# A four-layer graph network in one kernel: the attention layer's first tiles beside the layer before it, and denominators moved between column strips

## The chip, the cores and the metric

The kernel runs on one core of one Trainium2 chip. The metric is the device time of one execution in microseconds (us), as the median of several runs. Five engines work side by side, each through its own instruction stream in order: TensorE (PE, matrix products; its weight loads are PEld), VectorE (DVE), ScalarE (ACT), GpSimd (POOL) and SyncE (SP, which issues most DMAs). They wait for each other only at semaphores. Everything is fp32.

## The reference

There are 4096 nodes with 128 features and a dense weighted adjacency `adj` (4096 x 4096) of which most entries are zero. Four layers follow each other, each added to its input and normalised over the features:

```python
x = _layernorm(x + _L0_gnn_ref(...))   # relu((D^-1 A') x W^T + b)
x = _layernorm(x + _L1_gnn_ref(...))   # agg = adj @ x; message; GRU cell
x = _layernorm(x + _L2_gnn_ref(...))   # attention over adj, 4 heads of 32 features
x = _layernorm(x + _L3_gnn_ref(...))   # S @ (x W + B), S = exp(-(1/dist - 1/mu)^2 / 2 sigma^2) where dist < 0.5
```

The layer that matters here is the third (`L2`, the attention):

```python
C = alpha_src[None, :, :] + alpha_dst[:, None, :]
tau = adj_t * jnp.exp(jnp.maximum(0.2 * C, C))
tau_sum = jnp.sum(tau, axis=1, keepdims=True)
z = jnp.einsum('mnh,nhf->mhf', adj_t * (tau / tau_sum), h_prime)
```

## The kernel before

**Tiling.** The 4096 target nodes are cut into 8 chunks (`NCH`) of 512 columns, the 4096 source nodes into 32 tiles (`NT`) of 128. A 1 MB block of four tiles is loaded at a time into a ring of four slots. Each layer runs over 8 chunks of 32 tiles; the tail of a chunk (normalising, transposing, projecting) runs beside the products of the next chunk. Only the last chunk of a layer has no next chunk of the same layer beside it.

**The end of the second layer (L1).** After the last products of chunk 7, TensorE makes message and gate products (`l1_message`, `l1_products`), transposes the residual, transposes the normalised result and multiplies it with the attention weights (`l1_attend`, L559 to L565), which gives the 128 head features and 8 logits of chunk 7 in banks 1 and 2 of PSUM. ScalarE exponentiates the logits into `en`, `wn`, `vm` (`l1_exp`, L926), and VectorE scales the head features into `gat` (`l1_attend`, L1348). Meanwhile ScalarE still computes the stored "sense" matrix of the fourth layer for chunk 7 (`kept_sense(7, 3)`) and stores it by DMA. These four buffers lie in the same memory (`work`) as the tiles `tau` and `tau2` of the attention layer.

**The start of the attention layer (L2).** VectorE waits for its own `l1_attend(7)`, then builds all small weight columns (`l2_weights`, L1512 to L1545: `wd_h`, `wd_m`, `wd_a`, `wgx`, `wg`, `neg_h`, `wg_h`, and zeroed banks 5 and 7), waits for the four stores of the sense matrix and starts its tile loop. ScalarE waits for `gat` and copies the live rows of the four heads to banks 0 to 3 (`l2_live`, L998). The two GpSimd steps at this place are `l1_keep_x` for all eight chunks in a loop (L423 to L427) and then `square`.

**One tile of the attention layer.** VectorE makes four products `tau` (L1496), one per head. GpSimd multiplies two or three heads of it with the adjacency tile (`tau2`, L437), ScalarE squares the adjacency tile (`a_sq`, L1053) and the one or two masked heads (L1058, L1061). TensorE then makes three groups:

- `l2_den` (L652 to L663): the denominators, one product for each head, into bank 5;
- `l2_low_sums` (L665 to L692): three products for the masked heads into bank 7, and one into rows 96 to 98 of bank 5;
- `l2_num` (L694 to L711) of the tile before: the numerators, one product for each head, into bank 4.

Each product has at most 32 weight columns, so it takes one of four strips of the array: strip 0 writes PSUM rows 0 to 31, strip 1 rows 32 to 63, strip 2 rows 64 to 95 and strip 3 rows 96 to 127. A group of four products on the four strips is called a round here. Head 3 is masked in every tile; head 2 is masked in the odd tiles and in four even ones, `EXTRA = (4, 12, 20, 28)`. An `EXTRA` tile has two more products (L687 on strip 2, L688 on strip 3). A product of fp32 shows as two passes in the trace.

**Full-width products.** In chunks 1 to 7 the tail of the chunk before is in between: `l2_tail_low` after tile 2, `l2_tail_numerators` after tile 6, `l2_transpose` after tile 16 and `l2_project` after tile 18 (L713 to L729). They use all four strips. VectorE adds the bias to the projection at tile 20 (`l2_keep_h`, L1473), after a wait for it. In chunk 0 there is one small set of products on the four strips after tile 4 (`l2_transpose_v`), which ScalarE copies and stores before it goes on to tile 5 (`l2_keep_v`).

## Time and profile before

| | us |
|---|---|
| runs, median of 3 | 1584.54 (1582.51 to 1585.18) |
| profiled execution | 1582.04 |
| its span, first to last instruction | 1579.9 |
| PE busy | 1509.4 (96%) |
| VectorE busy | 1403.5 (89%) |
| ScalarE busy | 1048.5 (66%) |
| GpSimd busy | 851.4 (54%) |

The span is 2.1 us shorter than the execution's time. The attention layer lasts from 596 to about 1330 us of the span and is where three engines are nearly always busy. In a timeline line the first number is the start in us from the span's beginning, the second the time it lasts; `L1496` is the line of the kernel; what follows the operation is output <- inputs with their shape; `x4` is the number of instructions merged in the line; a bracket gives the idle time ahead of it and who ended it. `work` is the memory of `tau` and `tau2`, `ps` is PSUM, `wp` holds `wg`, `attd` holds `neg_h`, `t` is `t1` or `wg_h`. Times of a single operation overlap its neighbours, so what an operation costs its engine is read from start to start.

### The profile page before, as it was taken

How to read it: one execution, taken by the hardware profiler on the slowest of the kernel's cores; microseconds unless marked ns; L12 is line 12 of the kernel's file. 1: busy time of each engine (PE TensorE's matmuls, PEld its weight loads, DVE VectorE, ACT ScalarE, POOL GpSimd, SP SyncE). 2: the span in 40 equal slices, each digit the busy share in tenths (PEclk: the TensorE clock that was granted, in tenths of full speed). 3: DMA queues.
4: the chain of work that ended last, by engine and by line, in shares of the span. 5: the costliest groups of instructions: out<-in, count | busy, mean ns of one | idle time of the engine just before them, and what ended most of it. 6: DMA issues, size and time to landing. Idle time of an engine off the chain costs nothing.

```text
span 1579.9 us, 23684 instructions
## 1 busy us (share of the span) xinstructions
PE 1509.4 (96%) x8582; PEld 604.0 (38%) x8582; DVE 1403.5 (89%) x2039; ACT 1048.5 (66%) x1286; POOL 851.4 (54%) x303
## 2 busy tenths in 40 slices
PE   8999999899999968999999999999999999899997
PEld 3544454344444432333333333333333333444443
DVE  4777678899999979999999999999999999799894
ACT  2344445999999975555656565665656566988883
POOL 2443442011111118999999999999999996000000
PEclk9999999999999988999999999999999999999999
DMA  9878888888888851432332333223233225688871
GB/s 366 337 277 329 316 305 321 313 326 319 319 319 319 321 211 56 124 107 92 108 107 107 107 107 102 89 104 113 102 107 107 81 97 218 262 303 305 308 297 46
DMA packets 48858, 326.11 MB, mean 206 GB/s; under 512 B 5249, under 2 KB 5378, under 8 KB 10626
## 3 DMA queue, kind: packets, MB, share of 16 engines
q1 hardware_dynamic: 42576, 281.23, 49.0%
q10 hardware_dynamic: 6194, 43.61, 7.0%
q8 instruction: 67, 1.10, 0.3%
q14 instruction: 21, 0.17, 0.0%
HBM read 280.71 MB, written 44.11 MB: 206 GB/s over the span
## 4 chain that ended last, share of the span: by engine, by line
PE 68%; DVE 13%; ACT 12%; issue 4%; DMA 2%; POOL 0%; ACTq 0%; DVEq 0%; SPq 0%
PE ps L474 15%; PE ps L710 15%; PE ps L660 11%; PE ps L673 11%; PE ps L753 6%; ACT work L883 3%; DVE work L1569 2%; DVE ring L1568 2%; ACT work L887 2%; PE ps L690 2%; PE ps L661 1%; ACT work L877 1%; DVE work L1369 1%; DMA ring<-in_adjT_dram 1%; PE ps L662 1%
## 5 line engine op out<-in xcount | busy, mean ns | idle before, releaser
L437 POOL TENSOR_TENSOR work<-work,ring 128x1024 f32<-128x1024 f32 (+1 forms) x256 | 708.2, 2818 | 34.7 <-DVE work L1496 32.8
L1496 DVE SCALAR_TENSOR_TENSOR work<-ps,wn,ring 128x512 f32<-128x512 f32 x1024 | 677.6, 746 | 3.0 <-issue 1.9
L710 PE MATMUL ps<-work,gat 128*32 128x512 f32 x1216 | 301.6, 593 | 0.0
L660 PE MATMUL ps<-work,en 128*1 128x512 f32 x1024 | 265.4, 594 | 9.8 <-DVE work L1496 9.8
L673 PE MATMUL ps<-work,gat 128*32 128x512 f32 x512 | 262.5, 594 | 7.3 <-ACT work L1061 7.3
L661 PE MATMUL ps<-work,wd_h 128*2 128x512 f32 x512 | 262.5, 594 | 0.0
L662 PE MATMUL ps<-work,wd_m 128*3 128x512 f32 x512 | 262.5, 594 | 0.0
L690 PE MATMUL ps<-ring,wd_a 128*3 128x512 f32 x512 | 262.3, 594 | 0.0
L710 PE MATMUL ps<-work,wp 128*32 128x512 f32 x512 | 261.3, 592 | 0.0
L474 PE MATMUL ps<-ring,xb 128*128 128x512 f32 x512 | 234.4, 610 | 0.0
L753 PE MATMUL ps<-work,xt 128*128 128x512 f32 x512 | 226.8, 601 | 6.8 <-ACT work L1113 4.4
L474 PE MATMUL ps<-ring,xa 128*128 128x512 f32 x512 | 227.1, 599 | 5.2 <-DMA ring<-in_adjT_dram 5.2
L425 POOL TENSOR_TENSOR xa<-stage,bc 128x512 f32 x8 | 38.9, 4858 | 288.2 <-DVE stage L1230 288.2
L1058 ACT ACTIVATE work<-work 128x512 f32<-128x512 f32 x256 | 158.9, 621 | 36.7 <-DVE work L1496 35.1
L753 PEld LDWEIGHTS ps<-work,xt 128*128 128x128 f32 x512 | 97.2, 193 | 128.6 <-issue 115.6
L474 PEld LDWEIGHTS ps<-ring,xb 128*128 128x128 f32 x512 | 99.0, 197 | 117.2 <-issue 117.2
L1053 ACT ACTIVATE t<-ring 128x512 f32<-128x512 f32 x128 | 80.7, 630 | 94.4 <-PE ps L710 94.4
L474 PEld LDWEIGHTS ps<-ring,xa 128*128 128x128 f32 x512 | 96.3, 192 | 119.8 <-issue 115.2
L677 PE MATMUL ps<-work,attd 128*32 128x512 f32 x256 | 130.9, 593 | 0.0
L710 PE MATMUL ps<-work,t 128*32 128x512 f32 x256 | 130.7, 592 | 0.0
L710 PEld LDWEIGHTS ps<-work,gat 128*32 128x32 f32 x1216 | 67.8, 110 | 120.3 <-issue 112.2
L673 PEld LDWEIGHTS ps<-work,gat 128*32 128x32 f32 x512 | 53.5, 110 | 138.5 <-issue 104.0
(240 smaller groups left out, 2878.8 us busy)
## 6 DMA issues: line engine op xcount, KB each, us to landing
ring<-in_adjT_dram SPq DMA_DIRECT2D x152, 1024.0 KB, 6.9
ring<-in_adj_dram SPq DMA_DIRECT2D x64, 1024.0 KB, 4.9
s_kept<-work ACTq DMA_DIRECT2D x40, 1024.0 KB, 7.3
work<-s_kept SPq DMA_DIRECT2D x40, 1024.0 KB, 5.0
vnext<-v_rows SPq DMA_DIRECT2D x7, 1024.0 KB, 9.7
out_dram<-stage SPq DMA_DIRECT2D x8, 256.0 KB, 5.5
xt<-in_x_T_dram ACTq DMA_DIRECT2D x1, 1536.0 KB, 7.3
xa<-in_x_nat_dram SPq DMA_DIRECT2D x1, 1024.0 KB, 12.4
```

The costliest lines, as they stand in the source:

```text
L437: nc.gpsimd.tensor_tensor(tau2[:, nt % NTAU, 0:k, :], tau[:, nt % NTAU, 0:k, :], a.unsqueeze(1).broadcast_to([P, k, CH]), ALU.mult).then_i ...
L474: last = mm(to, x[:, jt * P:(jt + 1) * P], ring[:, b % RING, t, :], start=(jt == 0), stop=(jt == NT - 1))
L660: mm(bank[5][h * FO:h * FO + 1, :], en[:, nt, h:h + 1], tau[:, slot, h, :], **flags)
L661: mm(bank[5][HALF * FO:HALF * FO + 2, :], wd_h[:, nt, :], tau[:, slot, HALF, :], **flags)
L662: mm(bank[5][MASKED * FO:MASKED * FO + 3, :], wd_m[:, nt, :], tau[:, slot, MASKED, :], start=(nt == 0), stop=False).then_inc(l2_den_read, 1)
L673: mm(bank[7][0:FO, :], g_m, tau2[:, slot, MASKED, :], **flags)
L677: mm(bank[7][2 * FO:3 * FO, :], neg_h[:, nt // 2 * FO:(nt // 2 + 1) * FO], tau2[:, slot, HALF, :], start=False, stop=(nt == NT - 1))
L690: last = mm(bank[5][MASKED * FO:MASKED * FO + 3, :], wd_a[:, nt, :], a, start=False, stop=(nt == NT - 1))
L710: last = mm(bank[4][h * FO:(h + 1) * FO, :], g, tau2[:, slot, h, :], **flags)
L753: last = mm(sum_bank(c), xt[:, jt * P:(jt + 1) * P], inv[:, b, t * CH:(t + 1) * CH], start=(b == order[0] and t == 0), stop=(b == order[-1 ...
L1058: fn(tau2[:, slot, MASKED, :], tau[:, slot, MASKED, :], ACT.Square).then_inc(l2_c_sq, 1)
L1496: v.scalar_tensor_tensor(out=tau[:, nt % NTAU, h, :], in0=bank[h], scalar=wn[:, nt, h:h + 1], in1=a, op1=ALU.mult, op0=ALU.is_lt if h == M ...
```

## The change

- TensorE puts the head features of chunk 7 into banks 6 and 7 instead of 1 and 2.
- ScalarE fills banks 0 to 3 (`l2_live(0)`) ahead of `l1_keep_xt(7)`, waiting only for chunk 6's `gat`, and moves the last `kept_square`, `kept_exp` and its store behind it.
- VectorE builds the columns of tiles 0 to 27 (`l2_columns`) between `kept_refine(7, 3)` and `l1_argument(7)`, the wide weights of these tiles (`l2_weights`) behind the last normalising, then makes `tau` of tiles 0 and 1, and only then scales chunk 7's head features, zeroes bank 7 and goes on with tile 2. The columns of tiles 28 to 31 come from ScalarE (two of them in `l1_exp`, six in `l2_late_constants` after tile 8).
- TensorE's low sums of tile 0 wait for the zeroed bank 7, its denominators of tile 28 for the late columns.
- GpSimd keeps chunk 7's `x` after its first square, and the engines wait for the sense matrix's store slot by slot.
- `EXTRA` becomes (2, 10, 18, 26). In tiles 10 and 26 (`MOVED`) the denominators of heads 2 and 3 go to strips 0 and 1, and the selection matrix `sel_d` (built once, before the second layer, with three more small VectorE operations) adds them up.
- `l2_keep_h` moves from tile 20 to tile 23.

```diff
@@ -37,10 +37,12 @@
 LN_EXP = "natural_log_exp_and_others"
 HEAD_ORDER = (3, 2, 1, 0)
...
+LATE = NT - TPC
 HALF = 2
 ODD = NT // 2
-EXTRA = (4, 12, 20, 28)
-PLAIN = ((2, NT, 4), (0, NT, 8))
+EXTRA = (2, 10, 18, 26)
+MOVED = EXTRA[1::2]
+PLAIN = ((0, NT, 4), (6, NT, 8))
...
+        def with_logits(t0, t1, last):
+
+            pair = ps[:, 6:8, 0:2 * (F + 2 * HEADS)] if last else ps[:, 1:3, 0:2 * (F + 2 * HEADS)]
+            return pair.rearrange("p b (t k) -> p b t k", t=2)[:, :, :, t0:t1]
...
+            with pool.Fori(0, NCH - 1) as c:
+                l1_keep_x(c)
+
...
+                    if first and nt < NTAU:
+                        pool.wait_ge(kp_out[nt], 16 * NCH)
-
-            for j in range(KEPT):
-                pool.wait_ge(kp_out[j], 16 * NCH)
+                    if first and nt == 0:
+                        l1_keep_x(NCH - 1)
+
...
+                to = (bank[6], bank[7]) if c == NCH - 1 else (bank[1], bank[2])
                 for t in range(TPC):
-                    last = mm(bank[1 + t // 2][:, t % 2 * wide:(t % 2 + 1) * wide],
+                    last = mm(to[t // 2][:, t % 2 * wide:(t % 2 + 1) * wide],
...
+                if not tail and nt == LATE:
+                    pe.wait_ge(l2_late, 1)
                 pe.wait_ge(l2_tau, (c * NT + (nt + 1)) * HEADS)
                 for h in range(HALF):
-                    mm(bank[5][h * FO:h * FO + 1, :], en[:, nt, h:h + 1], tau[:, slot, h, :], **flags)
+                    if nt == 0:
+                        mm(bank[5][h * FO:h * FO + 3, :], wd_z[:, h, :], tau[:, slot, h, :], **flags)
+                    else:
+                        mm(bank[5][h * FO:h * FO + 1, :], en[:, nt, h:h + 1], tau[:, slot, h, :], **flags)
+                if nt in MOVED:
+                    x = MOVED.index(nt)
+                    mm(bank[5][0:3, :], wd_s[:, x, 0, :], tau[:, slot, HALF, :], **flags)
+                    mm(bank[5][FO:FO + 3, :], wd_s[:, x, 1, :], tau[:, slot, MASKED, :], **flags)\
+                        .then_inc(l2_den_read, 1)
+                    return
                 mm(bank[5][HALF * FO:HALF * FO + 2, :], wd_h[:, nt, :], tau[:, slot, HALF, :], **flags)
                 mm(bank[5][MASKED * FO:MASKED * FO + 3, :], wd_m[:, nt, :], tau[:, slot, MASKED, :],
...
+                elif nt == 0:
+                    pe.wait_ge(l2_ready, 2)
...
-            pe.wait_ge(l2_consts, 1)
+            pe.wait_ge(l2_ready, 1)
...
+                last = c == NCH - 1
+                src, dst = with_logits(F, F + HEADS, last), with_logits(F + HEADS, F + 2 * HEADS, last)
+                if last:
+                    fn(wd_m[:, LATE:NT, 0:1].rearrange("p (b t) k -> p b t k", b=2),
+                    fn(wd_h[:, LATE + 1:NT:2, 0:1], with_logits(F + HALF, F + HALF + 1, True)[:, :, 1, :],
...
+            def l2_late_constants():
+                act.wait_ge(l1_g, NCH)
+                act.wait_ge(l1_exps, 3 * NCH + 2)
+                odd = gat[:, :].rearrange("p (t f) -> p t f", f=P)[:, LATE + 1:NT:2, HALF * FO:(HALF + 1) * FO]
+                fn(neg_h.rearrange("p (t f) -> p t f", f=FO)[:, LATE // 2:, :], odd, ACT.Copy, scale=-1.0)\
+                    .then_inc(l2_late, 1)
...
             rstd_seed(NCH - 1, l1_var, l1_seed)
-            kept_sense(NCH - 1, 3)
-            kept_store(NCH - 1, 3)
-            l1_keep_xt(NCH - 1)
-            l1_exp(NCH - 1)
...
+                if first and nt < NTAU:
+                    act.wait_ge(kp_out[nt], 16 * NCH)
...
-
-            act.wait_ge(l1_g, NCH)
+                    if first and nt == 2 * TPB:
+                        l2_late_constants()
+
+            act.wait_ge(l1_g, NCH - 1)
             l2_live(0, first=True)
-            for j in range(KEPT):
-                act.wait_ge(kp_out[j], 16 * NCH)
+            l1_keep_xt(NCH - 1)
+            kept_square(NCH - 1, 3)
+            l1_exp(NCH - 1)
+            kept_exp(NCH - 1, 3)
+            kept_store(NCH - 1, 3)
...
-            def l1_attend(c):
-                dve.wait_ge(l1_exps, 3 * c + 3)
+            def l1_attend(c, final=False):
+                if final:
+                    for b in range(2):
+                        t = LATE + 2 * b
+                        v.tensor_tensor(wg.rearrange("p (t f) -> p t f", f=FO)[:, t:t + 2, :], heads[:, b, :, MASKED, :],
+                                        wd_m[:, t:t + 2, 0:1].broadcast_to([P, 2, FO]), ALU.mult).then_inc(l2_consts, 1)
+                        last = v.tensor_scalar(wg_h[:, t // 2 * FO:(t // 2 + 1) * FO], heads[:, b, 1, HALF, :],
+                                               wd_h[:, t + 1, 0:1], None, ALU.mult)
                 last.then_inc(l1_g, 1)
...
-            l1_chunk(NCH, kept=False)
-            l1_attend(NCH - 1)
...
-                    if tail and nt == 20:
+                    if tail and nt == 23:
                         l2_keep_h(c - 1)
...
+            def l2_columns():
+
                 for a, b, d in PLAIN:
                     v.memset(wd_h[:, a:b:d, 1:2], 0.0).then_inc(l2_consts, 1)
-                    v.tensor_copy(wd_h[:, a:b:d, 0:1], en[:, a:b:d, HALF:HALF + 1]).then_inc(l2_consts, 1)
-                v.tensor_tensor(wd_h[:, 1:NT:2, 0:1], e_h, w_h, ALU.mult).then_inc(l2_consts, 1)
...
+                x, d = MOVED[0], MOVED[1] - MOVED[0]
+                e_s, w_s = en[:, x:MOVED[1] + 1:d, HALF:], wn[:, x:MOVED[1] + 1:d, HALF:]
+                v.memset(wd_s[:, :, :, 0:1], 0.0).then_inc(l2_consts, 1)
+                v.tensor_tensor(wd_s[:, :, :, 1], e_s, w_s, ALU.mult).then_inc(l2_consts, 1)
+                v.tensor_scalar(wd_s[:, :, :, 2], e_s, -1.0, None, ALU.mult).then_inc(l2_consts, 1)
...
+            def l2_weights():
+
+                x, d = EXTRA[0], EXTRA[1] - EXTRA[0]
+                g_x, w_x = heads[:, x:LATE:d, HALF * FO:(HALF + 1) * FO], wn[:, x:LATE:d, HALF:HALF + 1]
+                v.tensor_tensor(g_m[:, 0:LATE, :], heads[:, 0:LATE, MASKED * FO:], w_m.broadcast_to([P, LATE, FO]),
+                                ALU.mult).then_inc(l2_consts, 1)
+                v.tensor_tensor(g_h[:, 0:LATE // 2, :], odd, w_h.broadcast_to([P, LATE // 2, FO]), ALU.mult)\
+                    .then_inc(l2_consts, 1)
+                v.tensor_tensor(wgx[:, 0, :, :], g_x, w_x.broadcast_to([P, len(EXTRA), FO]), ALU.mult)\
+                    .then_inc(l2_consts, 1)
+                v.tensor_scalar(wgx[:, 1, :, :], g_x, -1.0, None, ALU.mult).then_inc(l2_consts, 1)
+                v.memset(bank[5], 0.0).then_inc(l2_ready, 1)
+            l1_attend(NCH - 2)
+            kept_refine(NCH - 1, 3)
+            l2_columns()
+            l1_argument(NCH - 1)
+            l1_residual(NCH - 1)
+            l1_variance(NCH - 1)
+            l1_finish(NCH - 1)
+            dve.wait_ge(l2_vnext, HEADS)
+            l2_weights()
+            l2_chunk(0, tail=False, first=True, end=2)
+            l1_attend(NCH - 1, final=True)
             dve.wait_ge(l1_g, NCH)
-            l2_weights()
-            for j in range(KEPT):
-                dve.wait_ge(kp_out[j], 16 * NCH)
-            l2_chunk(0, tail=False, first=True)
+            v.memset(bank[7], 0.0).then_inc(l2_ready, 1)
+            l2_chunk(0, tail=False, first=True, begin=2)
...
```

## Rows read from the trace of the kernel before

**Rows 1.** By stretch: PE, PEld, DVE, ACT, POOL busy (count), granted clock, DMA share, GB/s.

```profile
575.00:599.00 24.00, 8.66 (x28) 4.24 (x30) 15.99 (x69) 12.89 (x21) 1.72 (x2) 0.64 0.11 44
778.30:870.10 91.80, 90.90 (x820) 29.77 (x816) 89.42 (x149) 55.16 (x101) 88.64 (x33) 1.00 0.29 104
```

**Rows 2.** Waits of TensorE over the run: us in total, times, longest.

```profile
PE ps L673 <- ACT work L1061: 7.3, 8, 1.1
```

**Rows 3.** Timeline of VectorE, 568 to 680 us: start, us, operation [idle before].

```profile
568.58 2.29 DVE L1370 SCALAR_TENSOR_TENSOR work<-work 128x2048 f32<-128x2048 f32 x1
573.01 0.75 DVE L1324 SCALAR_TENSOR_TENSOR pre<-ps,cp,t 128x512 f32<-128x512 f32 x1 [2.14 <-ACT t L910]
...
582.43 1.37 DVE L1230 TENSOR_SCALAR stage<-ps,rs,nm 128x128 f32<-128x128 f32 x4
589.18 0.76 DVE L1354 TENSOR_TENSOR gat<-ps,en 128x256 f32<-128x256 f32 x2 [5.38 <-ACT vm L934]
589.99 0.16 DVE L1520 COPY wd_h<-en 128x8 f32<-128x8 f32 x1
...
592.68 0.48 DVE L1539 MEMSET ps<- 128x512 f32 x1
...
593.61 1.21 DVE L1541 TENSOR_TENSOR wp<-gat,wn 128x1024 f32<-128x1024 f32 x1
...
595.66 84.37 DVE L1496 SCALAR_TENSOR_TENSOR work<-ps,wn,ring 128x512 f32<-128x512 f32 x128
```

**Rows 4.** Timeline of ScalarE, 581 to 592 us.

```profile
581.52 1.99 ACT L883 ACTIVATE work<-work,sc 128x2048 f32<-128x2048 f32 x1
...
585.95 0.60 ACT L920 ACTIVATE xt<-ps 128x512 f32<-128x512 f32 x1 [0.40 <-ACT work L887]
...
589.97 2.15 ACT L1007 ACTIVATE ps<-vnext 128x512 f32<-128x512 f32 x4 [0.82 <-DVE gat L1354]
```

**Rows 5.** Timeline of TensorE, 586 to 605 us.

```profile
586.60 2.18 PE L563 MATMUL ps<-wp,xt 128*128 128x136 f32 x8 [2.08 <-ACT xt L920]
598.53 1.02 PE L660 MATMUL ps<-work,en 128*1 128x512 f32 x2 [9.75 <-DVE work L1496]
...
600.19 1.06 PE L673 MATMUL ps<-work,gat 128*32 128x512 f32 x1
...
604.68 0.60 PE L660 MATMUL ps<-work,en 128*1 128x512 f32 x2
```

**Rows 6.** Timeline of GpSimd, 558 to 612 us.

```profile
558.16 5.37 POOL L425 TENSOR_TENSOR xa<-stage,bc 128x512 f32 x1 [34.46 <-DVE stage L1230]
583.98 1.28 POOL L425 TENSOR_TENSOR xa<-stage,bc 128x512 f32 x1 [20.45 <-DVE stage L1230]
598.56 13.95 POOL L437 TENSOR_TENSOR work<-work,ring 128x1536 f32<-128x1536 f32 x5 [13.30 <-DVE work L1496]
```

**Rows 7.** The page's issues of the sensing stores: count, size, us to landing.

```profile
s_kept<-work ACTq DMA_DIRECT2D x4, 1024.0 KB, 4.9
```

**Rows 8.** Timeline of TensorE around tile 20 of a middle chunk.

```profile
837.81 0.59 PE L662 MATMUL ps<-work,wd_m 128*3 128x512 f32 x1
...
838.67 0.61 PE L688 MATMUL ps<-rows,gat 128*32 128x512 f32 x1
...
839.52 0.59 PE L687 MATMUL ps<-work,wd 128*32 128x512 f32 x1
...
841.26 0.59 PE L662 MATMUL ps<-work,wd_m 128*3 128x512 f32 x1
...
843.84 0.59 PE L662 MATMUL ps<-work,wd_m 128*3 128x512 f32 x1
```

**Rows 9.** Timeline of TensorE around the full-width transposes after tile 6.

```profile
892.15 0.59 PE L710 MATMUL ps<-work,t 128*32 128x512 f32 x1
...
892.70 0.66 PE L453 MATMUL ps<-ident,agg 128*128 128x128 f32 x4
```

**Rows 10.** Timeline of VectorE: the projection of the last chunk kept.

```profile
835.41 0.69 DVE L1475 TENSOR_TENSOR xt<-ps,bc 128x512 f32 x1 [1.77 <-PE ps L648]
```

More of the change, by code:

```diff
@@ L178, in gnn_layers_kernel @@
         wd_h = sb("wd_h", [P, NT, 2])
+        wd_z = sb("wd_z", [P, 2, 3])
+        wd_s = sb("wd_s", [P, len(MOVED), 2, 3])
         wd_m = sb("wd_m", [P, NT, 3])
@@ L421, in _, with l1_keep_x @@
                 add(rows[:, :], total[:, 0:CH], total[:, CH:2 * CH], ALU.add).then_inc(l0_fold, 1)
-            with pool.Fori(0, NCH) as c:
+            def l1_keep_x(c):
                 pool.wait_ge(l1_norm, c + 1)
@@ L433, in square @@
                     pool.wait_ge(l2_tau, (c * NT + (nt + 1)) * HEADS)
-                    if not (first and nt < NTAU):
+                    if first and nt < NTAU:
+                        pool.wait_ge(kp_out[nt], 16 * NCH)
+                    else:
                         pool.wait_ge(l2_mult, c * NT + (nt - NTAU + 1))
@@ L1067, in l2_chunk @@
                         l2_live(c + 1)
-                    l2_square_masked(c, nt)
+                    l2_square_masked(c, nt, first)
                     if tail and nt == 0:
@@ L1346, in l1_finish @@
                 normalise(bank[6], l1_norm)
-            def l1_attend(c):
-                dve.wait_ge(l1_exps, 3 * c + 3)
+            def l1_attend(c, final=False):
+                dve.wait_ge(l1_exps, 3 * c + (5 if final else 3))
                 es = en[:, bass.ds(c * TPC, TPC), :].rearrange("p (b t) h -> p b t h", b=2)
                 g = gat[:, chunk(c)].rearrange("p (b t h f) -> p b t h f", b=2, t=2, h=HEADS)
-                heads = with_logits(0, F).rearrange("p b t (h f) -> p b t h f", h=HEADS)
+                heads = with_logits(0, F, final).rearrange("p b t (h f) -> p b t h f", h=HEADS)
                 for b in range(2):
@@ L1400, in _ @@
             step(v.tensor_tensor(sel_n[:, FO:2 * FO], ident[:, FO:2 * FO], ident[:, 0:FO], ALU.subtract))
-            step(v.tensor_copy(sel_d[:, 0:HEADS], ident[:, 0:P:FO]))
+            step(v.tensor_copy(sel_d[:, 0:HALF], ident[:, 0:HALF * FO:FO]))
+            for h in range(HALF):
+                at = (HALF + h) * FO
+                step(v.tensor_tensor(sel_d[:, HALF + h:HALF + h + 1], ident[:, at:at + 1],
+                                     ident[:, h * FO + 1:h * FO + 2], ALU.add))
             step(v.memset(sel_d[:, HEADS:HEADS + HALF], 0.0))
-            step(v.tensor_tensor(sel_d[:, HEADS + HALF:HEADS + HALF + 1], ident[:, HALF * FO + 1:HALF * FO + 2],
+            then(v.tensor_tensor(sel_d[:, HEADS + HALF:HEADS + HALF + 1], ident[:, HALF * FO + 1:HALF * FO + 2],
                                  ident[:, MASKED * FO + 2:MASKED * FO + 3], ALU.add))
-            v.tensor_copy(sel_d[:, HEADS + MASKED:HEADS + MASKED + 1],
-                          ident[:, MASKED * FO + 1:MASKED * FO + 2]).then_inc(s_sel, 1)
+            step(v.tensor_tensor(sel_d[:, HEADS + HALF:HEADS + HALF + 1], sel_d[:, HEADS + HALF:HEADS + HALF + 1],
+                                 ident[:, 2:3], ALU.add))
+            v.tensor_tensor(sel_d[:, HEADS + MASKED:HEADS + MASKED + 1], ident[:, MASKED * FO + 1:MASKED * FO + 2],
+                            ident[:, FO + 2:FO + 3], ALU.add).then_inc(s_sel, 1)
             kept_cut(0, 0, fresh=True)
@@ L1477, in l2_keep_h, with l2_chunk @@
                     .then_inc(l2_h, 1)
-            def l2_chunk(c, tail, first=False):
-                for nt in range(NT):
+            def l2_chunk(c, tail, first=False, begin=0, end=NT):
+                for nt in range(begin, end):
                     if nt % TPB == 0:
@@ L1539, in l2_weights @@
[L1539 to L1545 removed]
+                    v.tensor_copy(wd_h[:, a:LATE:d, 0:1], en[:, a:LATE:d, HALF:HALF + 1]).then_inc(l2_consts, 1)
```

61 lines of the change are left out of this document (30 added, 31 removed).

## The prediction, made before the changed kernel ran

> **What bounds the kernel now.** I read the busy times by stretch first. From 778 to 870 us, one chunk of the attention layer, TensorE is busy 90.9 of 91.8 us, VectorE 89.4, GpSimd 88.6, at full granted clock; from 575 to 599 us, where the second layer ends and the attention layer begins, TensorE is busy 8.7 of 24 us at a granted clock of 0.64 [rows 1]. So there are two places to judge: a gap that occurs once, and a chunk that occurs eight times, in which TensorE is ahead of two others by 1.5 and 2.3 us. Then TensorE's waits: in a chunk the only one is for ScalarE's second masked square, 7.3 us in 8 times [rows 2]. In the middle chunk VectorE waits 1.77 us for the projection, but that costs nothing as long as TensorE is the slower one [rows 10]. The rest of the chunk is TensorE's rounds: an ordinary tile takes 2.58 us (841.26 to 843.84), three rounds of 0.86; tile 20, an EXTRA tile, takes 3.45, one round more [rows 8].
>
> The gap, read from the timelines: VectorE normalises until 583.80, idles until 589.18, scales chunk 7's features until about 589.95, builds columns and weights until 595.66, then makes tau at 84.37/128 = 0.659 us each without a break [rows 3]. TensorE's attention product ends at 588.78 and its first denominators start at 598.53 [rows 5]. VectorE's work is what ends last there; what it waited for before (589.18) is the logits, late because ScalarE squares and exponentiates the sense matrix from 581.52 and reaches the transposed x only at 585.95 [rows 4].
>
> **The change part by part. 1, the new start.**
>
> *Columns.* Between 589.99 and 592.68 VectorE issues 34 small operations, 0.079 us each [rows 3]. `l2_columns` has 22 such and one of 448 elements. The three wide ones (1024 + 512 + 512 elements) take 593.61 to 595.66, 1.0 ns an element, so it costs 0.45. In all 2.2 us, from 570.87 (568.58 + 2.29), where VectorE idles 2.14 us until 573.01 [rows 3]. The idle time hides it; the overshoot is 0.1, and 0 to 0.3 with the bounds of the small ones. I take 0.
>
> *ScalarE.* It is free at 581.5. `l2_live(0)` costs 2.15 [rows 4] and ends at 583.7, before VectorE's normalised chunk at 583.80, so it delays nothing. The transposes add 0.7 (estimate: the full-width transposes elsewhere last 0.66 [rows 9]); `l1_keep_xt` starts at 584.5 instead of 585.95 and ends at 585.1. TensorE's product of 2.18 [rows 5] ends at 587.3, the exponentials at about 587.9. The second half of the sense matrix is then done at 590, its store is issued, and with the median of 7.3 us [rows 7] it has landed at 597.6. Slot 3 is needed by the squares of tile 3, at 598.6 below: hidden by one us, and if it is late it delays tile 3 alone.
>
> *VectorE.* From 583.80: `l2_weights` now has 896 + 448 + 128 + 128 = 1600 elements, 1.6 us, plus 0.5 for the one memset and 0.3 for two more starts: 2.4, until 586.2. Tau of tiles 0 and 1: 8 x 0.66 = 5.3, until 591.5. The final `l1_attend`: 0.76 [rows 3], four small ones 0.3, a wait for itself 0.2, memset 0.5: until 593.3. Its exponentials were ready 3.6 us earlier. So tile 2 starts at 593.3 instead of 595.66 + 5.27 = 600.9, 7.6 earlier.
>
> *TensorE.* Denominators of tile 0 start when its tau is there, at 588.8, but now the low sums wait for bank 7, until 593.3; behind them in TensorE's queue are the denominators of tile 1 and all else. That wait takes the place of the removed one. Before, it was four rounds from the low sums of tile 0 (600.19) to the denominators of tile 2 (604.68): 4.49 us [rows 5], part of it at the low clock, where a round takes 1.66 (598.53 to 600.19) instead of 0.86. Before, one slow round had run directly ahead; now a stop of about 3 us lies between. I count one round more at the low clock: 4.49 + 0.80 = 5.3, so tile 2 starts at 598.6 instead of 604.68: **6.1 us saved**. The ends: all four at full clock 3.4 (8.0 saved), all four at the low clock 6.6 (4.8 saved). From tile 2 on TensorE is slower than VectorE's 2.64 us a tile only through its extra rounds, and starts 2.7 us behind tile 2's tau (593.3 + 2.6 = 595.9), so VectorE does not stop it.
>
> *GpSimd.* Five squares with twelve heads took 13.95, 1.16 a head [rows 6]. The first now starts at 588.8 and, with three heads, ends at 592.3. Then comes chunk 7's x. It took 1.28 us when VectorE was idle and 5.37 when VectorE ran wide products with both inputs in SBUF [rows 6]. Now VectorE makes tau beside it, with one input in PSUM, as it does beside the squares, which run at the 1.16 a head; nearest row 1.28, so it ends at 593.6, and squares of tile 1 at 595.9. The numerators of tile 1 want them after 600. I take 0, the other end is a rival below. The Trainium skill ("SBUF — State Buffer", section "Who interferes with whom") says that a VectorE instruction with at most one SBUF input, outside its two-port modes, doesn't contend with GpSimd; by that rule the 1.28 holds.
>
> **2, the strips.** The two extra products of an EXTRA tile are on strips 2 and 3. After tile 20, strips 0 and 1 run a round ahead of strips 2 and 3: at 838.67 L688 (strip 3) starts, 0.85 us ahead of L687 (strip 2), which is before it in the program [rows 8]. The strips keep that lead until something needs all four. At the transposes after tile 6 a pass of head 2's numerators (strip 2) at 892.15 has no partner on strips 0 and 1, and only then come the transposes at 892.70 [rows 9]: the lead is lost. So rounds are to be counted between full-width products. A MOVED tile puts one more round on strips 0 and 1 and none on 2 and 3.
>
> Chunks 1 to 7, extra rounds by segment, before: tiles 0 to 2: 0; 3 to 6: 1 (tile 4); 7 to 16: 1 (12); 17 and 18: 0; 19 to 31: 2 (20, 28). After: 1 (tile 2); 0; 1 (10, strips 0 and 1); 1 (18); 1 (26, strips 0 and 1). Four and four: **nothing saved in a steady chunk**, since no segment has a plain and a moved EXTRA tile together, and between 26 and the next chunk's 2 lie the copies of banks 5 and 4 and the wait on the square [rows 2]. What changes is chunk 0, which has no tail. Its stop after tile 4, where ScalarE copies and stores before tile 5, is a point at which all strips meet. Before: 4, then 12, 20, 28, four rounds. After: 2, then 10 and 26 on strips 0 and 1 and 18 on strips 2 and 3, which go together: three rounds. **0.9 us saved**, between 0 (no strip works ahead) and 1.7 (they don't meet after tile 4).
>
> `l2_keep_h` at tile 23: the 1.77 us wait of VectorE [rows 10] goes, seven times. TensorE is the bound, so this gives 0, and VectorE runs further ahead until the four tau slots stop it. Up to 1 us if VectorE's wait is what makes TensorE late somewhere. The projection comes one round later (tile 18 is EXTRA), still ahead of tile 23. ScalarE has one more square at tiles 2 and 18, 0.5 each, one less at 4 and 20. The six late constants sit beside tile 9, where ScalarE has over 1 us of idle time in each tile (it is busy 55.2 of 91.8 us [rows 1]). The three more operations for `sel_d` are beside the second layer's first block, 0.3 us on VectorE, taken at 0 and at most 0.3.
>
> **Sum:** 6.1 + 0.9 = 7.0 us, between 4.8 and 10.7. The profiled execution goes from 1582.0 to 1575.0, span 1579.9 to 1572.9. It is 2.5 us below the median of the runs, so the median goes from 1584.5 to **1577.5**. Everything behind the attention layer (loads and stores included) starts from its last products and shifts with it.
>
> **Rivals.** *A, strips block each other (slower).* In a MOVED tile two products follow each other on strip 0 and two on strip 1, ahead of the low sums. If TensorE doesn't issue past a product that waits for its strip, strips 2 and 3 stand still while strips 0 and 1 work, and the low sums behind them start a round late on top of the extra one: 16 moved tiles x 0.86 = 13.8 slower than my case, 1591. It decides from half a round a tile (6.9 us). Against it: L688 does start past the waiting L687, and an EXTRA tile costs one round, not two [rows 8]. For it: there the strips are ahead by one product, here it would take two. The Trainium skill says ("TensorE: Matmul & The Clock Gate", Part 3, "The mechanism") that matmuls start and end in strict program order; by that rule this rival is right, while the 0.85 us between L688 and L687 speaks against it.
>
> *B, the start is eaten up.* GpSimd's x takes the 5.37, 4.1 more, and GpSimd is busy 88.6 of 91.8 us [rows 1], so it never makes that up; or the clock stays low for all of the first rounds. The start then saves 3 to 4.5 instead of 6.1: 1580.
>
> *C, the moved tiles pay in each chunk.* If the copies at the chunk's start let the strips keep their lead, tile 26 and the next tile 2 go together: a round in each of seven chunks, 6.0 us, and 1571.5. Against it: the first denominators of a chunk wait for a copy that starts after the last low sums, and the wait of rows 2 follows.
>
> *D, the gap is hidden anyway:* if VectorE's or GpSimd's pace and not the start sets the end of chunk 0, nothing moves, 1584. Against it: both start 7.6 us and more earlier as well.
>
> **How the numbers follow.** My case 0.60 (own range 1574.5 to 1580), A 0.07, B 0.14, C 0.13, D 0.06. The range 1571 to 1583 holds my case, B and most of C. A measurement of this kernel can tell about 0.2%, 3.2 us: faster (under 1581.4) 0.84, within 0.08, slower 0.08.
>
> **What would show it.** In the profile after: `l2_live` ends before the last normalising; VectorE's first tau at about 586; TensorE's first denominators at 589, a wait for VectorE's memset until 593, denominators of tile 2 at 598.6; GpSimd's last x at 1.3 us; VectorE's wait at the projection gone; chunk length of 91.8 us the same. A chunk of 90.9 would be C, one of 93.5 A. The prediction is wrong if a chunk's length changes by more than 0.3 us or the denominators of tile 2 start later than 601.

## The result, and the profile after

The changed kernel takes 1576.32 us (median of 5 runs, 1574.4 to 1578.83) where the kernel before takes 1584.54 (1582.51 to 1586.48). The ratio is 0.9952, with a 95% interval of 0.9938 to 0.9965: 5.5 to 9.8 us less. The profiled execution took 1575.96, its span is 1574.2; before they were 1582.04 and 1579.9. Among all runs of this document, one execution of the kernel before (1780 us) and one of a later kernel (2648 us) ran at a much lower granted clock, and the ratios leave them out.

The two stretches of [rows 1] after the change (same columns; the second is one chunk, from the first full-width product of a tail to the next one):

```profile
575.00:599.00 24.00, 15.87 (x64) 5.59 (x66) 21.53 (x52) 17.25 (x31) 9.99 (x5) 0.66 0.11 45
781.07:872.87 91.80, 90.91 (x820) 29.70 (x816) 89.63 (x150) 53.25 (x100) 88.56 (x33) 1.00 0.31 104
```

TensorE is busy 15.9 of the 24 us where it was 8.7; VectorE is now busy in 21.5 of them. The chunk is what it was, 91.80 us with TensorE busy 90.91. So the gain has to come from the start.

VectorE's timeline, which answers to [rows 3]:

```profile
570.64 0.16 DVE L1577 COPY wd_h<-en 128x7 f32<-128x7 f32 x1
...
571.88 0.39 DVE L1599 TENSOR_SCALAR attd<-gat 128x448 f32<-128x448 f32 x1
572.86 0.75 DVE L1370 SCALAR_TENSOR_TENSOR pre<-ps,cp,t 128x512 f32<-128x512 f32 x1 [0.59 <-ACT t L935]
...
582.20 1.37 DVE L1276 TENSOR_SCALAR stage<-ps,rs,nm 128x128 f32<-128x128 f32 x4
...
585.94 5.28 DVE L1551 SCALAR_TENSOR_TENSOR work<-ps,wn,ring 128x512 f32<-128x512 f32 x8
```

The columns fill VectorE's old idle time: 570.64 to 572.27, and 0.59 us of the 2.14 idle are still left. Its first `tau` starts at 585.94, not at 595.66, and there is no stop of 5.38 us for the logits any more.

ScalarE, for [rows 4]: the live rows now come first, then the copy of the transposed x, and the exponentials follow TensorE's product at once.

```profile
581.52 2.15 ACT L1046 ACTIVATE ps<-vnext 128x512 f32<-128x512 f32 x4
584.31 0.60 ACT L945 ACTIVATE xt<-ps 128x512 f32<-128x512 f32 x1 [0.64 <-PE ps L464]
...
587.18 0.18 ACT L958 ACTIVATE en<-ps 128x16 f32<-128x16 f32 x1 [0.38 <-PE ps L575]
...
587.50 2.03 ACT L912 ACTIVATE work<-work,sc 128x2048 f32<-128x2048 f32 x1
589.56 0.33 ACTq L920 DMA_DIRECT2D s_kept<-work  x1
```

TensorE, for [rows 5] (L675 and L677 are the denominators of heads 0 and 1, L698 the first low sum):

```profile
584.96 2.18 PE L575 MATMUL ps<-wp,xt 128*128 128x136 f32 x8 [0.69 <-ACT xt L945]
588.73 1.02 PE L675 MATMUL ps<-work,wd_z 128*3 128x512 f32 x2 [1.58 <-DVE work L1551]
...
593.18 1.06 PE L698 MATMUL ps<-work,gat 128*32 128x512 f32 x1 [2.56 <-DVE ps L1626]
...
599.06 0.59 PE L677 MATMUL ps<-work,en 128*1 128x512 f32 x2
...
680.47 0.60 PE L675 MATMUL ps<-work,wd_z 128*3 128x512 f32 x2
```

The idle 9.75 us ahead of the first denominators [rows 5] have become 1.58, and in their place stands the new wait of the low sums for the zeroed bank 7, 2.56 us. The denominators of tile 2 start at 599.06 instead of 604.68: 5.62 us earlier. The last line is the first denominator of chunk 1. In the kernel before it came at 686.92, so the lead there is 6.45:

```profile
686.92 0.60 PE L660 MATMUL ps<-work,en 128*1 128x512 f32 x2
```

GpSimd, for [rows 6]: `x` of chunk 7 (L431) comes between two squares and takes 1.26 us.

```profile
588.66 3.46 POOL L448 TENSOR_TENSOR work<-work,ring 128x1536 f32<-128x1536 f32 x1 [25.29 <-DVE work L1551]
592.08 1.26 POOL L431 TENSOR_TENSOR xa<-stage,bc 128x512 f32<-128x512 f32 x1
```

The long waits in the attention layer, from the view of waits (who waited, for whom: us in total, times, longest). TensorE's wait for the square is to the tenth what it was [rows 2]. VectorE's wait for the projection [rows 10], which was 12.4 us in seven times, is gone; two others of 12.3 us together have come in its place, 9.7 us for ScalarE's live rows (L1046) at the turn of the chunk and 2.6 for TensorE: VectorE still waits, as it needs less time for a chunk than TensorE, only elsewhere.

```profile
PE ps L698 <- ACT work L1102: 7.3, 8, 1.1
...
DVE work L1551 <- ACT ps L1046: 9.7, 7, 2.0
DVE work L1551 <- PE ps L685: 2.6, 7, 0.4
```

### The profile page after: what moved, and what is told of

Its sections match the earlier page's. It is cut to its first block, busy times and chain, and to the rows that moved or that the text cites. A ratio compares the mean times of both kernels' runs of the same rounds, so it can differ in the third digit from the quotient of the medians.

```text
span 1574.2 us, 23690 instructions
## 1 busy us (share of the span) xinstructions
PE 1507.6 (96%) x8582; PEld 602.3 (38%) x8582; DVE 1404.5 (89%) x2036; ACT 1035.6 (66%) x1294; POOL 849.8 (54%) x303
## 4 chain that ended last, share of the span: by engine, by line
PE 67%; DVE 14%; ACT 13%; issue 5%; DMA 1%; POOL 0%; ACTq 0%; DVEq 0%; SPq 0%
PE ps L735 15%; PE ps L485 14%; PE ps L698 12%; PE ps L677 12%; PE ps L778 5%; ACT work L908 3%; DVE work L1645 2%; DVE ring L1644 2%; ACT work L912 2%; ACT work L902 1%; DVE work L1422 1%; DVE work L1423 1%; PE ps L464 1%; ACT work L1157 1%; DMA ring<-in_adjT_dram 1%
## 5 line engine op out<-in xcount | busy, mean ns | idle before, releaser
L698 PE MATMUL ps<-work,gat 128*32 128x512 f32 x512 | 263.3, 596 | 9.9 <-ACT work L1102 7.3
L735 PE MATMUL ps<-work,gat 128*32 128x512 f32 x1216 | 268.2, 592 | 0.0
L677 PE MATMUL ps<-work,en 128*1 128x512 f32 x992 | 256.9, 594 | 0.0
L685 PE MATMUL ps<-work,wd_m 128*3 128x512 f32 x480 | 246.8, 596 | 0.0
L684 PE MATMUL ps<-work,wd_h 128*2 128x512 f32 x480 | 246.8, 596 | 0.0
L431 POOL TENSOR_TENSOR xa<-stage,bc 128x512 f32 (+1 forms) x8 | 38.9, 4856 | 267.5 <-DVE stage L1276 267.5
L698 PEld LDWEIGHTS ps<-work,gat 128*32 128x32 f32 x512 | 55.7, 110 | 164.4 <-issue 135.0
```

The source lines that it names most:

```text
L677: mm(bank[5][h * FO:h * FO + 1, :], en[:, nt, h:h + 1], tau[:, slot, h, :], **flags)
L684: mm(bank[5][HALF * FO:HALF * FO + 2, :], wd_h[:, nt, :], tau[:, slot, HALF, :], **flags)
L685: mm(bank[5][MASKED * FO:MASKED * FO + 3, :], wd_m[:, nt, :], tau[:, slot, MASKED, :], start=(nt == 0), stop=False).then_inc(l2_den_read, 1)
L698: mm(bank[7][0:FO, :], g_m, tau2[:, slot, MASKED, :], **flags)
L735: last = mm(bank[4][h * FO:(h + 1) * FO, :], g, tau2[:, slot, h, :], **flags)
```

## The experiments

The length of a chunk is read as the distance between the first full-width products of two tails: 91.76 us before, 91.80 after. Four kernels with the same code up to there start their first denominators between 586.54 and 590.78 us, so the layers ahead of it shift everything behind them by up to 4.2 us from execution to execution; what a part saves is therefore read from a landmark inside the same execution.

### The strips alone, the start alone

The first kernel has the new `EXTRA` and `MOVED` with the old start, and `l2_keep_h` stays at tile 20. The second has everything but the moved products:

```diff
-                if nt in MOVED:
+                if False:
```

> The kernel before with the strips' part alone: EXTRA = (2, 10, 18, 26), tiles 10 and 26 moved to strips 0 and 1, late product kept at tile 20, old start of the attention layer. Theory (rounds are counted between full-width products): the start does not move, chunk 0 has three extra rounds instead of four, a steady chunk four as before, so 0.9 us faster in chunk 0 and nothing else: 1583.6, a chunk of 91.8 us. Rival (moved tiles pay in every chunk): seven rounds more, 1577.6, chunk 90.9. Rival (most of the 8 us of the change is from the strips): 1578 or less.

> The changed kernel with the denominators of tiles 10 and 26 left on strips 2 and 3 (EXTRA = (2, 10, 18, 26), new start). Theory: denominators of tile 2 start at 599 us as in the changed kernel, chunk 0 has four extra rounds instead of three, steady chunks the same 91.8 us: 0.9 us slower than the changed kernel, 1577.2. Rival (the moved tiles pay in each chunk): 6 us slower, 1582.

Strips alone: 1583.18 against 1583.71, ratio 0.9997 (0.9984 to 1.0011). Start alone: 1575.86, ratio 0.9958 (0.9945 to 0.9972). The start is all of the gain that a run can tell. The 0.9 us of the strips is too small for a ratio, but not for a trace. From the denominators of tile 2 to the first denominators of chunk 1, TensorE took 82.24 us before (604.68 to 686.92), 82.25 with the start alone, and 81.41 with the strips alone and in the changed kernel. These are the strips-only kernel's marks (L666 tile 2, L664 chunk 1):

```profile
604.02 0.59 PE L666 MATMUL ps<-work,en 128*1 128x512 f32 x2
...
685.43 0.60 PE L664 MATMUL ps<-work,wd_z 128*3 128x512 f32 x2
```

So the strips save one round of 0.84 us, once, in chunk 0. With the old start this does not last: from the denominators of tile 2 to the first full-width product of the last tail, the strips-only kernel takes 727.76 us against 726.35 before. Its chunks are 0.04 us longer, and near the end of the layer TensorE waits for GpSimd's `tau2` ahead of the last numerators:

```profile
1329.90 0.62 PE L722 MATMUL ps<-work,gat 128*32 128x512 f32 x2 [1.67 <-POOL work L440]
```

Why GpSimd is later there is not shown. In the changed kernel the same distance is 725.84 us, and 726.57 with the start alone, so there 0.73 us of the round are left.

### Which tiles may pair, and in which order

The prediction paired tiles 10 and 18 in chunk 0. The trace shows another pair. In the changed kernel at tile 10 (TensorE, and in the last line ScalarE):

```profile
622.04 1.03 PE L677 MATMUL ps<-work,en 128*1 128x512 f32 x4
622.90 0.59 PE L680 MATMUL ps<-work,wd_s 128*3 128x512 f32 x1
...
622.91 0.62 PE L708 MATMUL ps<-a_sq,gat 128*32 128x512 f32 x1
622.92 0.62 PE L713 MATMUL ps<-t,gat 128*32 128x512 f32 x1
...
623.76 0.59 PE L698 MATMUL ps<-work,gat 128*32 128x512 f32 x1
```

```profile
619.72 0.63 ACT L1092 ACTIVATE a_sq<-ring 128x512 f32<-128x512 f32 x1 [0.90 <-PE ps L735]
```

At 622.04 only the denominators of heads 0 and 1 run, and strips 2 and 3 are idle for 0.86 us. They do not wait for an input: the last one that their next products need, `a_sq`, is ready at 620.35. The products stand in the program in this order: L677 (strip 0), L677 (1), L680 (0), L681 (1), L698 (0), L706 (1), L708 (2), L712 (2), L713 (3). At 622.91 L708 and L713 do start ahead of L698 and L706, which wait for strips 0 and 1 until 623.76. At 622.04 they did not; there L680 and L681 were waiting as well, so that strips 0 and 1 had two products each to come. The trace fits a limit of one waiting product on each strip: L698 needs strip 0, for which L680 already waits, and what stands behind L698 stays back. A limit on how many waiting products can be passed (three at 622.92, four would have been needed at 622.04) fits as well; no run separates the two. The Trainium skill ("TensorE: Matmul & The Clock Gate", Part 3, "The mechanism") says that matmuls start and end in program order. The traces differ: L708 starts 0.85 us ahead of L698, as L688 did ahead of L687 in [rows 8].

Seen from the strips: 0 and 1, whose products come first, can get a round ahead; 2 and 3 did not get past a moved tile. A plain `EXTRA` tile gives strips 0 and 1 that lead, and a `MOVED` one behind it uses it. In chunk 0 these are 18 and 26. From this follows an arrangement that saves in every chunk: a plain tile and a moved one, in that order, inside each segment between full-width products (7 to 16 and 19 to 31).

```diff
-EXTRA = (2, 10, 18, 26)
-PLAIN = ((0, NT, 4), (6, NT, 8))
+EXTRA = (8, 14, 20, 26)
+PLAIN = ((0, NT, 6), (4, NT, 6), (2, 3, 1))
```

with `MOVED` = 14 and 26. Its counterpart has the same four tiles and `MOVED = EXTRA[0::2]`, so that 8 and 20 are moved and come first.

> The changed kernel with EXTRA = (8, 14, 20, 26), moved tiles 14 and 26: now each of the two stretches between full-width products (tiles 7 to 16 and 19 to 31) has a plain EXTRA tile followed by a moved one. Theory (rounds counted between full-width products, a lead of strips 0 and 1 can be kept): two extra rounds in a steady chunk instead of four, TensorE's chunk 91.8 - 1.7 = 90.1 us; VectorE is busy 89.4 of it, so the chunk is 90.1 to 90.6: 8 to 12 us faster than the changed kernel, 1564 to 1568. Rival (moved tiles save nothing anywhere, TensorE is held by something else): 1576.

> As the kernel with pairs, EXTRA = (8, 14, 20, 26), but the moved tile comes first in each pair (8 and 20 moved, 14 and 26 plain). The trace after shows strips 2 and 3 idle for one round in a moved tile that comes without a lead. Theory from that trace (TensorE does not issue past a second product that waits on strips 0 and 1, so strips 2 and 3 can't get ahead): four extra rounds a chunk, 91.8 us, about 1576. Rival (a lead can be kept by either pair of strips, as my prediction had it): two rounds, the same time as with the plain tile first, 1564 to 1568.

Plain first: 1566.23 us, ratio 0.9895 (0.988 to 0.991), chunk 90.03 us. Moved first: 1573.92, ratio 0.994 (0.9925 to 0.9955), chunk 91.78. The same tiles, the same products, and a chunk 1.75 us apart, two rounds of 0.86. From the first denominators to the last tail the two executions took 723.21 and 736.16 us, 12.95 apart. The spans are only 6.0 apart (the medians 7.7): the execution with the moved tile first had begun the attention layer 4.2 us earlier, and another 2.7 us went back behind the last tail.

The low sum L708 is made on strip 2 once in two tiles, the even ones, and so serves as a clock. In the changed kernel, tiles 8, 10 and 12 of a middle chunk:

```profile
798.58 0.59 PE L708 MATMUL ps<-t,gat 128*32 128x512 f32 x1
...
803.73 0.62 PE L708 MATMUL ps<-a_sq,gat 128*32 128x512 f32 x1
...
809.76 0.59 PE L708 MATMUL ps<-t,gat 128*32 128x512 f32 x1
```

Two tiles take 5.15 (six rounds), and from the L708 of the moved tile 10 to the next one it is 6.03 (seven). With plain first, tiles 8, 10, 12, 14 and 16 (and L680, the moved product of tile 14):

```profile
797.40 0.59 PE L708 MATMUL ps<-t,gat 128*32 128x512 f32 x1
...
803.40 0.59 PE L708 MATMUL ps<-a_sq,gat 128*32 128x512 f32 x1
...
808.55 0.59 PE L708 MATMUL ps<-t,gat 128*32 128x512 f32 x1
...
812.83 0.59 PE L680 MATMUL ps<-work,wd_s 128*3 128x512 f32 x1
...
812.85 0.61 PE L708 MATMUL ps<-a_sq,gat 128*32 128x512 f32 x1
...
818.88 0.59 PE L708 MATMUL ps<-t,gat 128*32 128x512 f32 x1
```

The plain tile 8 costs its round (6.00), and from 808.55 to 818.88 four tiles take 10.33, four times 2.58, with the moved tile 14 among them at no cost. The whole chunk:

```profile
781.07:871.10 90.03, 89.14 (x820) 29.82 (x816) 89.37 (x149) 53.38 (x100) 88.53 (x33) 1.00 0.32 106
```

TensorE falls from 90.91 to 89.14, and VectorE, with 89.37, is now the busier one: by these busy times further rounds taken from TensorE would give at most 0.7 us a chunk (an estimate). From the first tail to the last, the distances of the changed kernel and of this one differ by 11.5 us (six chunks by 1.77, the last by 0.87). The span shows 9.8: this execution reached its first tail 0.6 us later (it began the attention layer 2.05 later), and behind the last tail 1.1 us went back, where the fourth layer waits 3.4 us instead of 2.3 for its first stored block.

### The start, cut shorter

The new wait for bank 7 and the low clock behind it are most of what is left of the gap. One kernel makes `tau` of one tile instead of two before it scales chunk 7's features:

```diff
-            l2_chunk(0, tail=False, first=True, end=2)
+            l2_chunk(0, tail=False, first=True, end=1)
...
-            l2_chunk(0, tail=False, first=True, begin=2)
+            l2_chunk(0, tail=False, first=True, begin=1)
```

The other gives TensorE products of no use (the identity by x, into bank 4, which is overwritten later) in the two stretches in which it waits:

```diff
+                    for _ in range(3):
+                        mm(bank[4][:, 0:CH // 2], ident[:, :], xt[:, 0:CH // 2], start=True, stop=True)
...
+            pe.wait_ge(l2_vnext, HEADS)
+            mm(bank[4], ident[:, :], xt[:, 0:CH], start=True, stop=True)
```

> The changed kernel, but VectorE scales chunk 7's features and zeroes bank 7 after the tau of tile 0 instead of after tiles 0 and 1. Theory (bank 7's zero is what the first low sums wait for, 2.56 us): low sums of tile 0 start at 591 instead of 593.2, held by ScalarE's squares instead; denominators of tile 1 at 593.3, when its tau is done; denominators of tile 2 1.6 us earlier than now, 2.4 if the clock rises sooner: 1574 to 1574.7. Rival (tau of tile 2 is the bound behind it, as it comes no earlier): 1576.

> The changed kernel with four products more whose result nobody reads (bank 4 is overwritten): one of 512 columns ahead of the first denominators, three of 256 columns in the wait for bank 7. Everything else is the same. Theory (the five slow rounds after the start are the clock, not the engines around): the granted clock is at its upper level when the low sums start at 593.2, three and a half rounds at 0.86 instead of 1.66 to 1.7, denominators of tile 2 at 596.7 instead of 599.0: 2.3 us faster than the changed kernel, 1574. Rival (the rounds are slow because squares and tau come late): 1576, and 1577 if the fillers delay the denominators.

One tile: 1574.88 against 1584.04, ratio 0.9945 (0.9928 to 0.9961). Useless products: 1573.04, ratio 0.9928 (0.9913 to 0.9944). Against the changed kernel (0.9938 to 0.9965) neither can be told apart by time alone; the traces can: from the first denominators to the last tail the changed kernel takes 736.17 us, the one-tile kernel 734.71 and the one with useless products 733.79. The useless products, TensorE's timeline:

```profile
587.34 1.73 PE L760 MATMUL ps<-xt,ident 128*128 128x512 f32 x2
589.12 0.60 PE L675 MATMUL ps<-work,wd_z 128*3 128x512 f32 x2
...
590.09 1.56 PE L697 MATMUL ps<-xt,ident 128*128 128x256 f32 x6
593.57 0.62 PE L700 MATMUL ps<-work,gat 128*32 128x512 f32 x1 [1.92 <-DVE ps L1630]
...
597.03 0.60 PE L677 MATMUL ps<-work,en 128*1 128x512 f32 x2
```

The products behind them last 0.60 instead of 1.02 to 1.07, and from the first low sums to the denominators of tile 2 it is 3.46 us instead of 5.88 in the changed kernel. So 2.4 us of the start are the clock, and they are still there at the last tail (736.17 against 733.79). By stretch in the changed kernel (same columns as rows 1):

```profile
585.00:588.00 3.00, 2.15 (x8) 1.82 (x8) 2.90 (x8) 2.62 (x7) 0.00 (x0) 0.50 0.00 0
588.00:594.00 6.00, 2.71 (x12) 0.33 (x16) 5.82 (x14) 4.96 (x8) 5.34 (x3) 0.50 0.42 175
594.00:598.00 4.00, 4.00 (x24) 0.99 (x20) 4.00 (x7) 2.78 (x5) 3.92 (x2) 0.50 0.00 0
598.00:602.00 4.00, 4.00 (x40) 1.15 (x36) 4.00 (x7) 1.15 (x2) 3.50 (x3) 0.99 0.00 0
```

With the products of no use:

```profile
588.00:592.00 4.00, 3.60 (x16) 1.20 (x14) 4.00 (x8) 3.60 (x6) 2.94 (x1) 0.91 0.31 131
```

The granted clock is 0.50 (1.2 GHz) from 585 on, so it was low before the wait for bank 7, and stays there until 598, though TensorE works without a break from 593.2 on; after that it is 0.99. Where TensorE had been kept at work, it is 0.91 already from 588 to 592, and the 1.92 us of idle time that are left ahead of 593.57 do not lower it: the products behind them last 0.60 to 0.62.

The one-tile cut, TensorE's timeline:

```profile
587.91 1.02 PE L675 MATMUL ps<-work,wd_z 128*3 128x512 f32 x2 [1.13 <-DVE work L1551]
...
590.87 1.03 PE L698 MATMUL ps<-work,gat 128*32 128x512 f32 x1 [1.07 <-ACT work L1099]
...
596.75 0.59 PE L677 MATMUL ps<-work,en 128*1 128x512 f32 x1
```

The wait for bank 7 is gone (the low sums now wait 1.07 us for the square). From the first denominators to those of tile 2 on the later strip it is 8.8 us instead of 10.3: 1.5 us less, and 1.46 at the last tail.

### The later `l2_keep_h`, under a shorter chunk

In the changed kernel the later tile took a wait from an engine that was not the bound. With the paired tiles VectorE is the busiest, so it could be expected to count here. This kernel puts `l2_keep_h` back:

```diff
-                    if tail and nt == 23:
+                    if tail and nt == 20:
```

> The kernel with pairs (EXTRA = (8, 14, 20, 26), 14 and 26 moved; 1566.2, chunk 90.03 us) with the late product kept at tile 20 as in the kernel before, instead of 23. Theory (in that kernel VectorE, busy 89.4 us a chunk, is as near to the bound as TensorE): the 1.8 us wait for the projection is no longer free, VectorE's chunk is 91.2 us, 1.2 us longer in seven chunks: 1574. Rival (TensorE alone is the bound there too, VectorE's four slots absorb the wait): 1566, chunk 90.0.

It took 1562.93 us, ratio 0.9862 (0.9844 to 0.9881), with a chunk of 90.04 us. The expected cost did not come. The reason stands in the waits of VectorE in this kernel:

```profile
DVE xt L1530 <- PE ps L660: 3.2, 8, 1.9
```

The wait is 1.91 us in chunk 1 and 0.15 to 0.17 in each chunk after it: once VectorE has waited, it runs that much later against TensorE and meets the projection all but ready. It did not cost even once: from the first denominators to the last tail this kernel takes 723.27 us, the paired tiles with the product at tile 23 take 723.21. In the kernel before, where TensorE is busy 1.5 us a chunk more than VectorE [rows 1], the wait came again in every chunk [rows 10]. That nearly equal pace (89.4 and 89.1 us busy) is the reason is read from these waits, and no run varies it.

### Both together, and all three

```diff
-            l2_chunk(0, tail=False, first=True, end=2)
+            l2_chunk(0, tail=False, first=True, end=1)
...
-            l2_chunk(0, tail=False, first=True, begin=2)
+            l2_chunk(0, tail=False, first=True, begin=1)
```

on top of the paired tiles, first alone, and in a last set beside a second run of the paired tiles and a kernel that has, in addition, two products of no use (512 columns ahead of the denominators, 256 ahead of the low sums).

> The kernel with pairs and, in addition, chunk 7's features scaled after the tau of tile 0 alone. Theory: both gains are in different places and add up, 1566.2 - 1.6 to 2.4: about 1564.2. Rival (in this kernel VectorE's pace sets the end of chunk 0, and its tile 2 starts no earlier): 1566.

> The kernel with moved denominators at tiles 14 and 26 and no other edit, once more, as the side to compare the other two with. The chunk is 90.0 us again and the ratio to the kernel before lies near 0.989. If it lies near 0.986, the 3 us by which the two later kernels stood below it came from the day's chip and not from their edits.

> The same with the first transition's split cut at one tile. By the theory of the start, the first denominators of the attention layer lie closer together by the 1.5 us that the one-tile cut alone gave (den(0) to den(2) in 8.8 us instead of 10.3), and nothing in the chunks changes: 1.5 us below pairs, ratio smaller by 0.001. The rival, that the shorter start only moves the wait to a later chunk: no difference to pairs.

> The same with two products of no use on TensorE in the start, 512 columns ahead of the first denominators and 256 ahead of the first low sums. Theory of the clock: the rounds from the first low sums to the third denominators run at full clock and take 3.5 us instead of 5.6 to 5.9; but with the one-tile cut VectorE's tau products are the later of the two, so at most 0.5 to 1.5 us of the 2.4 comes through and den(0) to den(2) is 7 to 8 us. Rival: the two edits take away the same wait, den(0) to den(2) stays at 8.1 to 8.8 and the time is that of the kernel with the one-tile cut alone; the products themselves cost up to 0.5 us.

| paired tiles | us | ratio to before |
|---|---|---|
| alone, first run | 1566.23 | 0.9895 (0.988 to 0.991) |
| alone, second run | 1562.5 | 0.9871 (0.9851 to 0.9891) |
| one tile first | 1562.52 | 0.9861 (0.984 to 0.9881) |
| one tile first, second run | 1560.45 | 0.986 (0.9842 to 0.9879) |
| one tile first, products of no use | 1560.16 | 0.9864 (0.9845 to 0.9883) |

The second run of the paired tiles alone lies 3.7 us below the first, so most of the distance between it and the later kernels came with the set, each of which ran on another chip, and not with an edit. In the last set the one-tile cut stands 2.05 us below paired tiles alone; with intervals that wide the medians don't prove it. The traces show it: from the first denominators to the last tail the two kernels with the cut take 720.72 and 720.67 us, paired tiles alone 723.21, 2.5 us more. That is more than the expected 1.5: with the cut the denominators of tile 2 come 8.1 us after the first in both, and not 8.8. The products of no use give next to nothing beyond it (0.3 us, and 720.33 us to the last tail). TensorE's timeline of that kernel:

```profile
588.13 0.60 PE L675 MATMUL ps<-work,wd_z 128*3 128x512 f32 x2 [0.19 <-DVE work L1554]
...
592.50 0.60 PE L677 MATMUL ps<-work,en 128*1 128x512 f32 x2 [0.39 <-DVE work L1554]
...
595.13 0.60 PE L677 MATMUL ps<-work,en 128*1 128x512 f32 x2
```

TensorE is at full clock and waits for VectorE's `tau` (0.39) instead: from the first denominators to those of tile 2 it is 7.0 us, where the one-tile kernel of the same set took 8.1. At the first denominators of chunk 1 only 0.3 of these 1.1 us are left (88.29 against 88.62 us after the first ones). With the paired tiles VectorE is the busiest engine of a chunk, and its `tau` (2.64 us a tile) starts no earlier; that this is why the rest is lost in chunk 0 is argued, not shown. The kernel of choice is the one with the paired tiles and the one-tile cut: 1560.45 to 1562.52 us, 1.4% under the kernel before and 14 to 16 us under the changed one.

## Why the prediction was right, and where it wasn't

**Steps of the start.** VectorE's columns were hidden, at 1.6 us instead of 2.2: 22 small operations at 0.056 us from start to start, and the wide one. `l2_live` ended at 583.7 as forecast, the first `tau` came at 585.94 (586.2), the first denominators at 588.73 (588.8), the low sums at 593.18 after a wait for the memset (593.3). `x` took 1.26 us (1.28). The prediction had VectorE's `tau` beside all of it. It stood beside the last 0.3 us alone (from 593.03); ahead of that VectorE made small products with one input in PSUM and the memset of bank 7. The Trainium skill ("SBUF — State Buffer", "Who interferes with whom") says that VectorE with at most one input in SBUF, outside its two-port modes, doesn't contend with GpSimd. The 1.26 us agree with this, but no run here puts the whole of `x` beside `tau`.

**The term that was mis-sized.** From the low sums to the denominators of tile 2 the prediction put one slow round more than before, 5.3 us; it took 5.88. The clock stayed at its low level until 598, so three of the four rounds were slow (593.18 to 598.18, 5.0 us) and the fourth took 0.88. The prediction had an end for all four ("all four at the low clock", 6.6) and took 5.3. Hence 5.62 us saved instead of 6.1, and 0.23 of these were there already ahead of the new start, since the normalising started at 582.20 instead of 582.43. The experiment with products of no use shows the clock to be the cause.

**The strips.** One round in chunk 0, 0.84 us against 0.9, and nothing in a steady chunk: both right in size, by luck in part. The pairing behind it was wrong. The prediction held that strips 2 and 3 can lead as strips 0 and 1 do and paired 10 with 18; in fact tile 10 paid its full round, and 18 paired with 26. The step that failed is "10 and 26 on strips 0 and 1 and 18 on strips 2 and 3, which go together": the count of three rounds came out right only because a moved tile also follows 18. By the prediction's rule the kernel with the moved tile first would have saved two rounds a chunk; it saved none (91.78 us).

**Rival A** had half of the mechanism: strips 2 and 3 do stand still for a round in a moved tile without a lead. The other half, that the low sums start a round late on top, did not come, since L708 starts beside L680: strips 2 and 3 lose only the round that strips 0 and 1 need anyway, and a chunk of 93.5 did not come. **Rival C** was priced at a chunk of 90.9 with the tiles as they are; that did not come either. But its thought, a pair in each chunk, is what the paired tiles do with other numbers. **Rival B** is out by `x` at 1.26 us; its other half, a clock that stays low, came for three rounds of four and cost 0.6 us, so that 5.62 us were saved and not 3 to 4.5. **Rival D** is out by the 6.45 us of lead at chunk 1, of which 6.13 are left at the last tail (1324.90 instead of 1331.03); the steady chunks took the other 0.3 at 0.04 each.

**`l2_keep_h`:** 0 was right for a steady chunk: 91.80 us in the changed kernel as in the strips-only kernel, which keeps tile 20. The later thought that it would count with a shorter chunk fell, above.

**The store.** The prediction took 7.3 us for the store's landing and let it land at 597.6. [rows 7] does not show that figure: 7.3 is the median over all forty such stores in the profile's page, while the row of [rows 7] gives 4.9 for the four issued between 550 and 600 us. The two issued between 570 and 600 us in the changed kernel have a median of 3.9. By that, issued at 589.56, the last one is down at about 593.5 (an estimate). No engine waited for it, and the number had no part in the sum.

**The sum.** 5.62 and 0.84 are 6.46, against 7.0; the span fell by 5.7, the profiled execution by 6.07, the medians by 8.2 (1576.32 against the 1577.5 forecast). The interval of 5.5 to 9.8 us holds both 6.1 and 8.2, so the median came nearer to the forecast than the steps can account for.

## What to carry to other kernels

Count column strips by what stands ahead in the program: here the strips whose products come first in a group got ahead, and the others did not, so work is best moved to the leading strips, and behind, not ahead of, the tile that gave them the lead. When a gap on TensorE is closed from the VectorE side, price the first rounds behind it at the low clock, until the trace shows 0.99 again. And before taking a wait from the busiest engine, see whether it would be met again in the next period: between two engines of nearly equal pace it came once here, and cost nothing.

## What the runs showed of the hardware

- A product on a free strip starts ahead of products before it that wait for busy strips: past one at 838.67 [rows 8], past three at 622.92 (L713 ahead of L698, L706 and L712). It did not start where strips 0 and 1 had two products each to come (622.04 to 622.90, strips 2 and 3 idle).
- The granted clock was 0.50 from 585 us on, through the 2.56 us without a product and for another 4.8 us of unbroken work. With 3.3 us of useless products in the waits a pass behind them took 0.43 us instead of 0.85.
- Small VectorE operations on 2 to 32 elements a partition cost 0.056 us from start to start here (22 of them from 570.64 to 571.88), against 0.079 in [rows 3].
